# The last product of a two-layer attention and FFN kernel: two column halves in two banks, or 256 columns in one

**Profiler page.** The page is one execution under the profiler, slowest core; times in us unless marked ns, Lnnn a source line. Parts: engine busy times, 40 slices in busy tenths (PEclk is TensorE's granted clock), DMA queues, the critical chain, the costliest instruction groups (busy, mean ns, idle before and its releaser), DMA issues.

```text
span 83.6 us, 1415 instructions; the slowest of 8 cores (75.5 to 83.6 us)
## 1 busy us (share of the span) xinstructions
PE 78.3 (94%) x461; PEld 60.8 (73%) x461; DVE 42.1 (50%) x125; ACT 44.6 (53%) x102; POOL 48.3 (58%) x73
## 2 busy tenths in 40 slices
PE   4999999999999999999999999999997979899970
PEld 1349789757799998999999999876855739354660
DVE  1240055276545553333333368795759838478440
ACT  6012462744999965555551122238879899651310
POOL 6030228298899999999999200873498404165000
PEclk9999998888888888888888888888888888888888
DMA  1969999999999999999999500000005600000002
GB/s 17 219 110 282 315 303 329 311 316 295 319 351 371 316 307 335 319 314 313 349 274 339 227 32 0 0 0 8 0 4 209 261 0 0 0 0 0 0 8 63
DMA packets 5365, 15.08 MB, mean 180 GB/s; under 512 B 607, under 2 KB 1262, under 8 KB 5358
## 3 DMA queue, kind: packets, MB, share of 16 engines
q1 hardware_dynamic: 5214, 14.92, 56.2%
q10 hardware_dynamic: 144, 0.07, 0.3%
HBM read 14.85 MB, written 0.14 MB: 179 GB/s over the span
## 4 chain that ended last, share of the span: by engine, by line
PE 87%; POOL 4%; DVE 4%; issue 1%; DVEq 0%
PE bank L1063 22%; PE bank L1091 16%; PE bank L944 12%; PE bank L972 5%; PE bank L1081 4%; PE bank L1170 3%; PE bank L1101 2%; PE bank L1051 2%; POOL w2n L521 2%; PE bank L1215 2%; POOL w1n L509 2%; PE bank L1037 2%; PE bank L1026 2%; PE bank L1196 2%; PE bank L1018 1%; PE bank L1007 1%
## 5 line engine op out<-in xcount | busy, mean ns | idle before, releaser
L468 POOL TENSOR_TENSOR up_lo<-up_raw,up_hi 128x704 fp32r<-128x704 f32 x17 | 28.2, 1703 | 1.6 <-ACT up_hi L808 1.6
L1091 PE MATMUL bank<-down_w,hid_t 128*128 128x256 f32 x50 | 16.0, 441 | 0.0
L878 ACT ACTIVATE sg<-bank,rstd 128x176 f32<-128x176 f32 x18 | 7.3, 412 | 13.9 <-PE bank L1063 13.9
L944 PE MATMUL bank<-zeros_b 128*128 128x512 bf16 x37 | 12.9, 482 | 1.2 <-DVE zeros_b L563 1.2
L808 ACT CAST up_hi<-up_raw 128x704 fp32r<-128x704 f32 x17 | 13.0, 785 | 0.0
L647 DVE COPY hid_t<-bank 128x128 f32<-128x128 f32 (+1 forms) x15 | 5.0, 335 | 14.6 <-PE bank L1081 14.5
L1063 PE MATMUL bank<-up_hi,xt_hi 128*128 128x352 f32 x34 | 11.8, 434 | 0.0
L1091 PEld LDWEIGHTS bank<-down_w,hid_t 128*128 128x128 f32 x50 | 9.7, 222 | 1.5 <-ACT hid_t L885 0.6
L1063 PE MATMUL bank<-up_hi,xt_lo 128*128 128x352 f32 x34 | 9.0, 351 | 0.0
L1063 PE MATMUL bank<-up_lo,xt_hi 128*128 128x352 f32 x34 | 9.0, 351 | 0.0
L944 PEld LDWEIGHTS bank<-zeros_b 128*128 128x128 bf16 x37 | 4.1, 116 | 6.2 <-issue 4.7
(11 more groups left out here) (186 smaller groups left out, 124.3 us busy)
## 6 DMA issues: line engine op xcount, KB each, us to landing
up_raw<-moe_up_dram SPq DMA_DIRECT2D x17, 352.0 KB, 11.8
down_w<-moe_down_dram SPq DMA_DIRECT2D x5, 640.0 KB, 14.6
sw_b<-sw_dram SPq DMA_DIRECT2D x1, 960.0 KB, 4.4
w1n<-w_dram SPq DMA_DIRECT2D x1, 768.0 KB, 16.3
w2n<-w_dram SPq DMA_DIRECT2D x1, 704.0 KB, 19.6
w1n<-w_dram SPq DMA_DIRECT2D x1, 640.0 KB, 18.7
arena<-ctx_t_dram SPq DMA_DIRECT2D x2, 256.0 KB, 5.0
arena<-ctx_t_dram SPq DMA_DIRECT2D x1, 512.0 KB, 7.4
```

The source lines that it names most:

```text
L468: nc.gpsimd.tensor_tensor(up_lo[:, i, :], up_raw[:, k % RAWS, 0:KD * UP], up_hi[:, i, :].bitcast(F32), ALU.subtract).then_inc(w_lo, 1)
L878: nc.scalar.activation(sg[:, e % 2, :], GU[e % GUS][:, 0:EI], ACT.Silu, scale=rstd[:, 2:3]).then_inc(silu_done, 1)
L944: mm(bank[b][:], zeros_b[:, 0:P], zeros_b[:], start=True, stop=True)
L1091: last = mm(ACC, hid_t[:, e % HTS, o:o + P], down_w[:, j, :], start=False, stop=j == CH - 1)
```

**Old kernel.**

| what | us |
|---|---|
| time, median of 3 runs | 85.6 (85.33 to 85.64) |
| the profiled execution | 85.32 |
| its span on the slowest core (core 1) | 83.6 |
| span of cores 0, 1, 4, 5 (granted clock 0.838 to 0.839) | 83.1 to 83.6 |
| span of cores 2, 3, 6, 7 (granted clock 0.996 to 1.000) | 75.5 to 75.7 |
| TensorE busy in the span | 78.3 (94%) |
| VectorE busy in the span | 42.1 (50%) |

**Task.**

```python
def _L1_ffn_ref(x, w_gate_up, w_down):
    QMAX, EPS = 127.0, 1e-08
    def _ste(v, axis):   # quantise and scale back
        scale = jnp.maximum(jnp.max(jnp.abs(v), axis=axis, keepdims=True) / QMAX, EPS)
        return jnp.clip(jnp.round(v / scale), -QMAX, QMAX) * scale
    xq = _ste(x, axis=-1)
    w1q = _ste(w_gate_up, axis=-1)
    gate, up = split(einsum('bsh,oh->bso', xq, w1q))      # 704 columns each
    hq = _ste(jax.nn.silu(gate) * up, axis=-1)
    w2q = _ste(w_down, axis=-1)
    return jnp.einsum('bsi,oi->bso', hq, w2q)             # 704 -> 256
...
x = x + _L1_ffn_ref(_layernorm(x, axis=-1), L1_ffn_w_gate_up, L1_ffn_w_down)
```

**Change tried.** The seven steps of the last product are done once each, with 256 columns into bank 0; its end is signalled once. VectorE scales all 256 columns in one operation. Both queues wait for it and store half of the rows each: rows 0 to 63 from ScalarE's queue, rows 64 to 127 from SyncE's.

```diff
-        DN_PS = [bank[0][:, 0:P], bank[4][:, 0:P]]
+        DN_PS = bank[0][:, 0:D]
...
-            sp.wait_ge(y_ready, KD)
-            sp.dma_start(out[:, P:], o4[:, P:]).then_inc(out_done, 16)
+            sp.wait_ge(y_ready, 1)
+            sp.dma_start(out[P // 2:, :], o4[P // 2:, :]).then_inc(out_done, 16)
...
-            for c in range(KD):
-                cols = slice(c * P, (c + 1) * P)
-                dve.wait_ge(dn_done, c + 1)
-                nc.vector.scalar_tensor_tensor(out=o4[:, cols], in0=DN_PS[c], scalar=sh[:, 3:4],
-                                               in1=sw_b[:, 2 * I4 + c * P:2 * I4 + (c + 1) * P],
-                                               op0=ALU.mult, op1=ALU.mult).then_inc(y_ready, 1)
+            dve.wait_ge(dn_done, 1)
+            nc.vector.scalar_tensor_tensor(out=o4[:], in0=DN_PS, scalar=sh[:, 3:4], in1=sw_b[:, 2 * I4:2 * I4 + D],
+                                           op0=ALU.mult, op1=ALU.mult).then_inc(y_ready, 1)
...
-            act.dma_start(out[:, 0:P], o4[:, 0:P]).then_inc(out_done_act, 16)
+            act.dma_start(out[0:P // 2, :], o4[0:P // 2, :]).then_inc(out_done_act, 16)
...
-            for n in range(KD):
-                mm(DN_PS[n], ident, wy[:, n * P:(n + 1) * P], start=True, stop=False)
+            mm(DN_PS, ident, wy[:], start=True, stop=False)
...
-                for n in range(KD):
-                    last = mm(DN_PS[n], hqt[0:rows, c, :], w2q[0:rows, c, n * P:(n + 1) * P], start=False, stop=c == C4 - 1)
-                    if c == C4 - 1:
-                        last.then_inc(dn_done, 1)
+                last = mm(DN_PS, hqt[0:rows, c, :], w2q[0:rows, c, :], start=False, stop=c == C4 - 1)
+            last.then_inc(dn_done, 1)
```

**After the run.** The edit cost 1.4% of the run time.

| what | us |
|---|---|
| time before, median of 6 runs | 85.33 (85.08 to 85.64) |
| time after, median of 6 runs | 86.59 (86.1 to 86.75) |
| ratio, 95% interval | 1.0135 (1.0089 to 1.018) |
| profiled execution after, its time and longest span (core 3) | 86.7, 85.0 |
| spans of its other seven cores | 83.6 to 84.0 |

The kernel became slower by 1.35%; this ratio compares only executions in a like state of the chip, and so isn't that of the two medians, which lie 1.26 us (1.5%) apart. All eight cores of the profiled execution ran at a granted clock of 0.833 to 0.838; cores at full clock end some 8 us earlier, so they don't set the time in either kernel.

A forecast was written before the change was run, and what follows sets the result against it. It took the kernel's end to be bound by a chain: last product on TensorE, scaling on VectorE, store. Gains of 0.05, 0.13 and 0.1 us sum to about 0.3 us, giving 85.3 us, range 84.75 to 85.75 us.

The forecast's parts named there:

- The product ends 0.10 us earlier: Last product on TensorE: 256-column matmuls starting every 0.132 us would end it at 80.95 us, 0.10 us earlier.
- The scaling begins 0.05 us earlier: VectorE at the kernel's end: scaling now waits for the whole product, so it begins only about 0.05 us earlier.
- One scaling takes 0.48 us instead of 0.61 us: VectorE at the kernel's end: one scaling of 256 columns replaces two, 0.13 us less.
- The stores land 0.1 us sooner, being half as many pieces: Final stores: 64 KB each in half as many pieces of twice the size, 0.1 us less; starting together may cancel it.
- The forecast's strongest way to a slower time: Final stores: issued together from half the partitions each, they land 0.7 us later, about 86.1 us; chance of slower 0.09.

**Why the prediction of a slight gain was wrong.**

The measured time rose by 1.26 us, from 85.33 to 86.59 us, where a fall of 0.3 us was forecast, from the 85.6 us of the first three runs to 85.3 us. Runs that change one thing gave two causes. One is the store by row halves, both issued at one moment: put alone into the kernel before, it took 85.97 us against 85.37 us, 0.6 us more. The other, which costs the most when taken alone, is that TensorE's stream is shorter by 16 instructions: with only the product widened the kernel took 86.6 us against 85.44 us for the kernel before, and with 16 instructions given back in the opening fillers 85.58 us. The two costs add up to 1.76 us, more than the changed kernel lost. Its latest cores ended at 84.7 to 85.0 us in four executions of six, those of the kernel with the product alone widened at 84.9 to 85.3 us in three of five, so where a core was late the slower stores hardly showed; no run shows why.

- **"The product ends 0.10 us earlier": wrong, it gained nothing.** It took 1.06 us for 12 matmuls of 128 columns and 1.06 us for 6 of 256. The spacing of 0.075 us that the estimate took from the first and the last start was a mean over a gap: in the trace the starts stand 0.065 us apart, but 0.17 us ahead of the last chunk, the one of 64 rows, so 0.10 us is lost there. In the changed kernel the starts stand 0.131 us apart, twice 0.065, and 0.24 us ahead of the last chunk, so the loss is still there (weight loading sat idle for 0.25 us ahead of the 64-row load). Halving the number of matmuls gave back nothing at equal columns.
- **"The scaling begins 0.05 us earlier": wrong.** From the first residual matmul to the start of the scaling it was 81.02 - 79.44 = 1.58 us before and 80.53 - 78.90 = 1.63 us after (core 1 of both), 0.05 us later: the one scaling waits for all columns, where the first of the two waited only for its half.
- **"One scaling takes 0.48 us instead of 0.61 us": right.** The trace has 484 ns for 256 columns. The last store is issued 0.52 us after the scaling begins instead of 0.63.
- **"The stores land 0.1 us sooner, being half as many pieces": this failed most among the terms of the sum.** They land after 2.1 and 2.3 us instead of 1.6, and the end comes 2.75 us after the last issue instead of 1.95. Two parts of this were told apart. The shape: a store of 64 rows takes 0.54 us to issue and 2.0 us to land even when it starts 0.34 us from the other, and 64 KB by column halves take 0.34 and 1.6 us. The common start: column halves issued at one moment end 2.3 us after it, where the kernel before, which issues them 0.25 us apart, ends 2.05 us (mean of its cores) after the last issue; row halves end 2.75 us after it together and 2.5 us when 0.34 us apart. But counted from the first issue the ends are the same within 0.1 us (2.3 and 2.3 us, 2.75 and 2.8 us), so starting together costs only where the first data could have left earlier. Rows of 1 KB as such are not to blame, since one store of all 128 rows, 128 KB, landed after 1.7 to 1.9 us. The Trainium skill, SBUF — State Buffer, section "Door 1: The DMA port swizzle", says that partitions 0 to 63 reach only one half of the memory's 16 DMA ports, and 64 to 127 the other; the traces agree so far that 64 KB from 64 partitions, with the other store issued 0.34 us away, held the DMA engines for 4.3 to 4.4 us in total on either queue (0.093 and 0.094 x 16 x 2.9 us), 64 KB from 128 partitions in pieces of 512 B for 3.5 to 3.6 us (0.100 and 0.103 x 16 x 2.2 us), and 128 KB from 128 partitions in pieces of 1 KB for 6.0 us, 3.0 us for each 64 KB. Issued at one moment, the two row halves took 4.9 and 3.1 us, which shows nothing for the second, and no run here looked at the ports.
- **The forecast's strongest way to a slower time, two stores from half of the partitions each, issued together and landing 0.7 us later: this came true, but it is only part of the loss.** It was priced at 86.1 us, and the stores alone gave 85.97 us; the 0.7 us rested on no row, and the trace has 0.8 us. The remaining 0.6 us, up to 86.59 us, is not in it. This way was held for unlikely, with a chance of 0.09 for a slower kernel, though nothing in the profile before had a store of 64 partitions to weigh it by.
- **Missed altogether: what 16 TensorE instructions fewer do to the instruction fetch.** Before, the last 16 KB fetch ended before the first store packet on every traced core. With 16 TensorE instructions fewer it no longer comes at a fixed place: of 40 traced cores it was early on 6, ran beside the stores on 2, came after the end on 1, and was not in the last 18 us on 31; with the instructions given back, it was 2.8 to 4.0 us ahead of the last store packet on all 24. Where it ran beside the stores, the end came 0.8 us later: 3.53 against 2.75 us after the issue in the changed kernel, 3.13 against 2.3 us with column halves. One such core sets the time of the whole execution. Among the kernels whose stores span all 128 rows, some core ended at 84.7 us or later in 9 of 15 executions with the shorter stream, and in none of 23 with the full one whose last cores ran at a clock of 0.84 (the highest was 84.4 us, once, in the kernel before). So the count of instructions is shown to matter; that a late core is one whose fetch meets its stores is seen in those two traces alone, of which only that of the changed kernel, 85.0 us on core 3, set the time, and is inferred for the rest. The Trainium skill, Runtime: NRT & Kernel Launch, section "Instruction fetch mechanics", says that each engine's instructions are refilled in blocks of 16 KiB, which are 256 instructions, over a DMA queue; the traces agree, with fetches of 16,384 bytes, and the last one moved when 16 TensorE instructions were taken out or put in. The section also calls the cost of a block's boundary mostly hidden; here it was, until the fetch met the last transfer.

What stays open:

- What the fetch costs in the changed kernel itself: with the 16 instructions given back it was measured only on cores at full clock, where it took 78.84 us against 77.6 us for the kernel before. That is 1.24 us more, though on none of its traced cores the fetch came near the stores. In the traced execution a late load of the context put one core 0.7 us behind the next; the rest is not explained beyond the slower stores.
- Whether the cut fillers do anything but lengthen the stream. They were never tried in the kernel before; the opening took 3.59 us with 8 fillers of 512 columns and with 16 of 256.
- Why, past the moved boundary, the fetch comes at such different moments on different cores.
- Why the time exceeds the longest span by 1.9 to 2.1 us in most executions with the shorter stream and no late core (85.69 - 83.7, 85.79 - 83.8), and by 1.65 to 1.85 us in nearly all others. Four such executions with stores over all 128 rows, at 85.67 to 85.79 us, took 0.25 to 0.4 us more than the kernel before on the same chip, and the two of them that were traced have no fetch beside the stores. A fetch after the end of the span would fit, but was only seen once, on a core where it started 1.0 us after that end.

**What to carry to other kernels.**

A tuned kernel's tail is also placed against its instruction fetches: after a change in the number of an engine's instructions, look for instruction packets beside the last transfers on every core, and if the time moves without a reason in the chain, give the instructions back somewhere harmless and measure again before judging the change. Cut a final store so that each part still spans all 128 partitions, and let the parts start as their data come ready (it took 1.95 to 2.3 us from the last issue to the end here), or use one store (2.05 to 2.35 us); two row halves took 2.75 us. Take the spacing of repeated matmuls from neighbouring starts, not from the first and the last, which hide a gap.

**What the runs showed of the hardware that was not expected.**

- A 16 KB instruction fetch is one packet of 0.9 to 1.4 us. On the two cores where it ran beside the 64 KB stores, these landed 0.7 to 0.8 us later: 7 of 160 and 13 of 288 store packets started after all the others, which were in time. With 10 and 18 packets for each of 16 DMA engines on average, that fits packets that wait behind the fetch on one engine, but this is inferred, as the trace doesn't say which engine carried a packet.
- The issue of a store of 64 rows of 1 KB took 0.53 to 0.57 us on either queue in all 32 cores traced with it, that of 128 rows of 512 B or 1 KB 0.34 to 0.37 us: fewer rows took longer.
- Two stores of 128 rows, issued within 0.01 us of each other, landed after 1.6 to 1.7 and 1.8 to 1.9 us on the seven cores without a fetch beside them; 0.25 us apart about half landed after 1.6 us and the others after 1.7 to 1.95 us.
- At a granted clock of 0.81, 128 columns in bf16 start every 0.065 us and 256 every 0.131 us: with a new weight load for each matmul the rate per column is the same.
